# Moving remainders between VectorE and GpSimd, and reordering the start, in a stack of four conditioned layers

**Profiler page.** One profiled execution on the slowest core, in us unless ns is written; L12 is line 12 of the kernel. 1 busy time (PEld: TensorE's weight loads), 2 busy tenths in 40 slices (PEclk: granted clock), 3 DMA queues, 4 the chain that ended last, 5 costly groups with the idle time before them and its releaser, 6 DMA issues.

```text
span 1131.2 us, 28478 instructions
## 1 busy us (share of the span) xinstructions
PE 1105.2 (98%) x6074; PEld 925.7 (82%) x6074; DVE 919.6 (81%) x1355; ACT 776.5 (69%) x1821; POOL 709.6 (63%) x861
## 2 busy tenths in 40 slices
PE   7999999999999999999999999999999999999996
PEld 5778888887788888888788888887888888788885
DVE  7789987878877787788888877778878788888876
ACT  4676767767676676777677667667677677676764
POOL 6689976567655655656656655656565666565563
PEclk9999999999999999999999999999999999999998
DMA  8998979888997998899799889888987999798981
GB/s 293 363 403 314 314 272 353 311 300 310 368 316 276 339 325 304 298 332 346 281 329 367 295 289 346 305 306 325 338 318 276 335 322 350 273 377 299 318 296 74
DMA packets 98135, 355.08 MB, mean 314 GB/s; under 512 B 11936, under 2 KB 12066, under 8 KB 80384
## 3 DMA queue, kind: packets, MB, share of 16 engines
q1 hardware_dynamic: 96624, 352.10, 87.4%
q10 hardware_dynamic: 1296, 0.80, 0.2%
HBM read 318.51 MB, written 34.34 MB: 312 GB/s over the span
## 4 chain that ended last, share of the span: by engine, by line
PE 90%; DMA 3%; DVE 2%; issue 2%; SPq 2%; ACT 1%; DVEq 0%; POOL 0%; POOLq 0%; ACTq 0%
PE ps_mix L1114 10%; PE ps_l L1141 10%; PE ps_l L1103 10%; PE ps_l L1087 9%; PE ps_l L1131 9%; PE ps_l L1135 9%; PE ps_hT L1161 9%; PE ps_l L1098 5%; PE ps_x3T L1151 5%; PE ps_l L1091 5%; PE ps_y L1181 2%; PE ps_y L1184 2%; PE ps_y L1182 2%; DVE w_lo L911 1%; DMA rows<-sample_rows 1%
## 5 line engine op out<-in xcount | busy, mean ns | idle before, releaser
L656 ACT ACTIVATE w_hi<-w_in 128x1024 fp32r<-128x1024 f32 x256 | 270.9, 1059 | 226.8 <-POOL w_in L513 226.8
L911 DVE TENSOR_TENSOR w_lo<-w_in,w_hi 128x1024 fp32r<-128x1024 f32 x256 | 344.1, 1344 | 18.1 <-ACT w_hi L656 16.8
L526 POOL TENSOR_SCALAR var_eps<-square_sum 128x1 f32<-128x1 f32 x128 | 24.4, 190 | 374.7 <-DVE w_lo L911 290.4
L940 DVE TENSOR_TENSOR x<-ps_l,rows 128x512 f32<-128x512 f32 x126 | 87.0, 690 | 114.2 <-PE ps_l L1141 112.7
L702 ACT ACTIVATE x3T<-ps_x3T,minus_bup 128x128 f32<-128x128 f32 x512 | 145.9, 367 | 37.0 <-PE ps_x3T L1151 35.5
L545 POOL TENSOR_TENSOR x_beta<-x,rows 128x512 f32<-128x512 f32 x128 | 168.5, 1316 | 0.0
L513 POOL TENSOR_TENSOR w_in<-w_in,ident 128x512 f32<-128x512 f32 x128 | 165.4, 1292 | 2.0 <-DMA w_in<-W 1.2
L520 POOL TENSOR_TENSOR x_lo<-x_in,x_hi 128x512 fp32r<-128x512 f32 x127 | 163.9, 1291 | 1.0 <-ACT x_hi L632 1.0
L1087 PE MATMUL ps_l<-w_hi,x_hi 128*128 128x512 f32 x512 | 151.2, 417 | 0.0
L1114 PEld LDWEIGHTS ps_mix<-mix,x 128*128 128x128 f32 x1024 | 124.3, 191 | 31.4 <-issue 29.7
L1141 PE MATMUL ps_l<-w_lo,x2T_hi 128*128 128x512 f32 x512 | 139.1, 391 | 6.0 <-DVE w_lo L911 6.0
(11 more groups left out here) (150 smaller groups left out, 1874.2 us busy)
## 6 DMA issues: line engine op xcount, KB each, us to landing
w_in<-W SPq DMA_DIRECT2D x128, 1024.0 KB, 6.4
rows<-sample_rows SPq DMA_DIRECT2D x128, 768.0 KB, 7.0
x_in<-xT SPq DMA_DIRECT2D x128, 256.0 KB, 6.1
w_in<-W SPq DMA_DIRECT2D x128, 256.0 KB, 5.0
out<-yb SPq DMA_DIRECT2D x128, 256.0 KB, 6.6
w_in<-W0T SPq DMA_DIRECT2D x7, 1024.0 KB, 5.1
w_in<-W0T SPq DMA_DIRECT2D x4, 512.0 KB, 5.8
wup_raw<-Wup SPq DMA_DIRECT2D x7, 256.0 KB, 6.1
```

Source lines behind the costliest of these rows:

```text
L656: act.activation(w2_hi[:, halves[n]], w2_in[s % WB][:, halves[n]], ACT.Copy).then_inc(w2_hi_made, 1)
L911: dve.tensor_tensor(w2_lo[:, half], w2_in[s % WB][:, half], w2_hi[:, half].bitcast(fp32), ALU.subtract).then_inc(w2_lo_made, 1)
```

**Timings so far.**

| what | value |
|---|---|
| median of three runs | 1139.03 us (1137.39 to 1139.06) |
| the profiled execution's own time, its span | 1133.95 us, 1131.2 us |
| busy: PE, DVE, ACT, POOL | 1105.2, 919.6, 776.5, 709.6 us |
| PE busy from 0 to 40 us | 2.19, 3.46, 3.75, 3.87, 5.00, 5.00, 4.03, 5.00 us in stretches of 5 us |
| granted clock, 5 to 10, 10 to 15, 15 to 20, 20 to 25 us | 1.00, 0.75, 0.91, 1.00 |
| PE busy from 200 to 1000 us | 794.40 of 800 us |
| first product of L0 (L1087) of successive turns starts at | 60.58, 69.94, 78.49, 87.19, 96.25, 105.33 us |

**Reference program.**

```python
W = weight[subject_id]                                   # L0: 8 subjects, 512 x 512
x = x + einsum('bnh,boh->bno', x, W) + b[subject]
a = amplitudes ** delta_t; ang = frequencies * delta_t   # L1: rotates each pair of tokens
c, s = a * cos(ang), a * sin(ang)
x = x + stack([c * x0 - s * x1, s * x0 + c * x1])
x = x + einsum('bsd,bdh->bsh', x, W[category]) + b       # L2: 64 categories, 512 x 512
h = relu(x @ W1[language] + b1)                          # L3: 9 ids in use, adapter 512 -> 128 -> 512
y = x + h @ W2[language] + b2
x = x + layernorm(y) * gamma[language] + beta[language]
```

**Change tried.**

- The remainders of Wup (wup_lo) are made by GpSimd at the end of turns 3 to 7 and no longer by VectorE in turns 4 to 8.
- GpSimd makes the powers and coefficients of all groups but the first from turn 9 on, and no longer from turn 1 on.
- VectorE makes the remainder of W0 (w0_lo) behind both halves of the remainder of W2 from turn 2 on; from sample 3 on TensorE waits for the mix of the same sample ahead of the products with w0_lo.
- The coefficients of samples 0 and 1 are made by ScalarE in four small operations, and the first diagonal right behind them, ahead of the rounding of x of sample 1. GpSimd's three operations for them are gone.
- In turn 1 ScalarE copies x3T ahead of its other work. TensorE does down(0) ahead of rotate(1), and has 28 dummy matmuls in two groups at the start and not 18.

```diff
@@ -51,7 +51,7 @@
-    COEF_FIRST, COEF_TURN = 24, 8
+    COEF_FIRST, COEF_TURN, COEF_FROM = 24, 8, 9
     coef_groups = [slice(2, 2 + COEF_FIRST)] + \
@@ -153,6 +153,7 @@
         iplaces, isubjects = iplaces.bitcast(i32), isubjects.bitcast(i32)
+        ones_col = stats_cols[:, 39:40]
         idle_col = stats_cols[:, 38:39]
@@ -462,7 +463,8 @@
             pool.memset(eps[:, :], LN_EPS).then_inc(zeroed, 1)
-            pool.wait_ge(zeroed, 4)
+            pool.memset(ones_col, 1.0).then_inc(zeroed, 1)
+            pool.wait_ge(zeroed, 5)
             pool.affine_select(out=ident[:, :], in_=ident[:, :], compare_op=ALU.not_equal, fill=1.0,
@@ -544,6 +546,12 @@
                     .then_inc(x3beta_made, 1)
+
+            def rest_of_wup(n):
+
+                pool.wait_ge(wup_hi_made, n + 1)
+                pool.tensor_tensor(wup_lo[:, wup_parts[n]], wup_sb[:, wup_parts[n]],
+                                   wup_hi[:, wup_parts[n]].bitcast(fp32), ALU.subtract).then_inc(wup_lo_made, 1)
@@ -564,10 +572,6 @@
             fold_early_w0(0, 1)
-            pool.wait_ge(pair_trig_made, 1)
-            pool.tensor_tensor(sin1[:, 0:2], pair_power, pair_trig[:, 0:2], ALU.mult).then_inc(pair_made, 1)
-            pair_link(pool.tensor_tensor(cos1[:, 0:2], pair_power, pair_trig[:, 2:4], ALU.mult))
-            pool.tensor_scalar(cos1[:, 0:2], cos1[:, 0:2], 1.0, None, ALU.add).then_inc(pair_made, 1)
             fold_w2(0)
@@ -597,9 +601,12 @@
                     fold_w0(s + 3)
-                if s < len(coef_groups):
-                    powers(coef_groups[s])
-                    coefficients(coef_groups[s], 2 + s)
+                if FIRST_ROUNDED <= s < FIRST_ROUNDED + len(wup_parts):
+                    rest_of_wup(s - FIRST_ROUNDED)
+                group = s - COEF_FROM + 1
+                if 1 <= group < len(coef_groups):
+                    powers(coef_groups[group])
+                    coefficients(coef_groups[group], 2 + group)
             rest_of_h(LAST)
@@ -703,7 +710,7 @@
-            act.wait_ge(zeroed, 4)
+            act.wait_ge(zeroed, 5)
             act.activation(idle_col, minus_half[:, :], ACT.Sin)
@@ -718,10 +725,16 @@
             act.activation(pair_trig, pair_red, ACT.Sin).then_inc(pair_trig_made, 1)
+            act.wait_ge(pair_trig_made, 1)
+            for n in range(2):
+                act.activation(cos1[:, n:n + 1], pair_trig[:, 2 + n:3 + n], ACT.Identity, bias=ones_col,
+                               scale=pair_power[:, n:n + 1]).then_inc(pair_made, 1)
+                act.activation(sin1[:, n:n + 1], pair_trig[:, n:n + 1], ACT.Copy,
+                               scale=pair_power[:, n:n + 1]).then_inc(pair_made, 1)
+            act.wait_ge(consts_made, 3)
+            act.wait_ge(pair_made, 4)
+            make_diag(0)
             round_x(1)
-            act.wait_ge(consts_made, 3)
-            act.wait_ge(pair_made, 2)
-            make_diag(0)
             act.wait_ge(picks_turned, 1)
@@ -764,6 +777,8 @@
                     round_wup(s - FIRST_ROUNDED)
+                if s == 1:
+                    copy_x3T(s, lang)
                 if s < LAST - 1:
@@ -771,7 +786,8 @@
                     make_diag(s + 2)
-                copy_x3T(s, lang)
+                if s > 1:
+                    copy_x3T(s, lang)
                 if s < LAST:
@@ -878,7 +894,7 @@
                 if s == 0:
-                    dve.wait_ge(pair_made, 2)
+                    dve.wait_ge(pair_made, 4)
                 dve.wait_ge(diag_made, s + 1)
@@ -938,12 +954,6 @@
                 dve.tensor_tensor(x3[s % X3B][:, :], ps_l2[:, :], rows[s % RB][:, bias_of], ALU.add).then_inc(x3_made, 1)
-
-            def rest_of_wup(n):
-
-                dve.wait_ge(wup_hi_made, n + 1)
-                dve.tensor_tensor(wup_lo[:, wup_parts[n]], wup_sb[:, wup_parts[n]],
-                                  wup_hi[:, wup_parts[n]].bitcast(fp32), ALU.subtract).then_inc(wup_lo_made, 1)
@@ -999,11 +1009,12 @@
                 rest_of_x2T(s)
-                if FIRST_ROUNDED < s <= FIRST_ROUNDED + len(wup_parts):
-                    rest_of_wup(s - FIRST_ROUNDED - 1)
-                if s < LAST:
+                if s == 1:
+                    rest_of_w0(s + 1, (0, 1), first)
+                rest_of_w2(s, 1)
+                if 2 <= s < LAST:
+
                     rest_of_w0(s + 1, (1,) if in_two_turns(s + 1) else (0, 1), first)
-                rest_of_w2(s, 1)
                 if s == 1:
@@ -1036,8 +1047,9 @@
             pe.wait_ge(consts_made, 3)
-            stay_busy(6)
-            stay_busy(12)
+            stay_busy(18)
+            pe.wait_ge(onehot_made, 2)
+            stay_busy(10)
             pe.wait_ge(onehot_made, 4)
@@ -1093,10 +1105,11 @@
-
                 for c in range(C // 2, C):
...
                               start=False, stop=False)
+                if s >= 3:
+                    pe.wait_ge(mix_made, s + 1)
                 for c in range(C):
@@ -1194,8 +1207,8 @@
             l0_back(1)
+            down(0)
             rotate(1)
-            down(0)
```

**Effect.** About level: a run takes 0.33% less time than it did.

| | before | after |
|---|---|---|
| median (lowest to highest) of 20 runs each | 1135.94 us (1131.77 to 1139.06) | 1132.39 us (1130.81 to 1133.44) |
| profiled execution, its span | 1133.95 us, 1131.2 us | 1131.62 us, 1129.6 us |

The ratio is 0.9967 with a 95% interval from 0.9957 to 0.9978, a gain of 3.55 us by the medians (1135.94 - 1132.39). The two profiled executions differ by only 2.33 us, or 1.6 us of span, so part of the gain lies in something the profiled execution of before did not suffer from. The spread shrank from 7.3 to 2.6 us. The 1139.03 us of the page before was the median of three runs; 20 runs have a median 3.1 us lower.

The account below looks back on a forecast made before the run. TensorE was taken to bound the kernel from about 45 us to the end. Terms of 1.8, 1.2 and 2.4 us made 5.4 us, cut to 4.5 us for other waits: 1134.5 us, range 1131.5 to 1138.0 us.

Parts of the forecast that it names:

- Wup: VectorE, turns from 87.19 and 96.25 us: without five remainders of 1.22 us they fall back towards 8.55 us, gaining about 1.2 us.
- the start: Before and in the first turns: dummies give full clock, earlier diagonal, down(0) and x3T copy fill TensorE's gaps; 1.8 us.
- W0's remainder: TensorE's 6.0 us of waits for w_lo become shorter waits for mix; 0.4 us at each of six places, 2.4 us.
- strongest way to the other side: GpSimd's subtractions run far slower beside VectorE's work; TensorE stalls 1.3 us in turns 3 to 7, about 1142 us; slower: 0.05.
- The move of the adapter's first product: At the start, down(0) ahead of rotate(1) fills TensorE's 0.97 us gap, for about 0.8 us.
- The earlier diagonal and the clock together: At the start, ten added matmuls give full clock and ScalarE makes the diagonal before 17.12 us; weights still late, 0.5 us.
- The earlier copy of x3T: At the start, it takes about 0.5 us off a 0.82 us wait.

**Why the prediction was right, and where its sum was wrong.**

The prediction was 1134.5 us (from 1131.5 to 1138.0) and a gain of 4.5 us; measured were 1132.39 us and a gain of 3.55 us. The way was right and the size near, but one of its three terms, work for GpSimd instead of VectorE, had the wrong sign, and another, the start, missed most of what it was for. That the sum came near is luck in part: the first was 4.6 us too high (1.2 of gain against 3.4 of loss) and the second too low by some 2 us. The forecast time also stood on a median of three runs, 1139.03 us, where 20 runs gave 1135.94 us.

The main cause of the measured gain is two parts of about equal size, a start that loses less clock and a better order of VectorE's remainders, which outweigh a third that costs as much as either. Undone alone in the changed kernel, the new order of the start is worth 3.5 us (1135.92 against 1132.39 us), W0's remainder behind that of W2 2.9 us (1135.30 us), and the new dummies 0.7 us (1133.07 us); Wup's remainders on GpSimd cost 3.4 us (1128.95 us without it). 3.5 + 2.9 + 0.7 - 3.4 = 3.7 us, against 3.55 us measured; the nearness of that sum proves little, since two parts work against the same loss. The later powers of GpSimd were not tested by themselves. At equal clock little is left: the runs at a mean granted clock of 0.997 and 0.998 have a median of 1132.37 us before (four runs) and 1131.45 us after (15 runs). So about 0.9 us of the gain is a shorter program, in which W0's order and Wup nearly cancel, and the rest goes with the clock.

- **W0's remainder (predicted 2.4 us).** The step was that TensorE's 6.0 us of waiting for the remainder of W2, in turns with a new W0, would shrink because it has other products to do meanwhile, and that the new wait for the mix costs nothing in an ordinary turn. Right, and a little under-sized: with this part undone alone the kernel took 2.9 us more; with it alone, the kernel before gained 2.5 us, and 2.5 us also at the same clock of 0.994. A turn with a new W0 went from 9.79 to 9.38 us, ordinary turns stayed at 8.45 us.

- **Wup (predicted 1.2 us of gain).** The step that failed is that GpSimd gets roughly as much work as it gives away, so that VectorE's relief is free. The amount of work was not the point, its time was. In the turn that begins at 86.55 us, as in its neighbours, GpSimd's subtraction starts (86.19 us) while VectorE makes the first half of W2's remainder and stands until that is done, and then VectorE's second half stands until the subtraction is done: VectorE's operation took 2.83 us and not 1.22 us, GpSimd's 3.42 us, and four turns in a row took 8.91 to 9.47 us, where before the change they took 8.55 to 9.08 us. With Wup put back on VectorE and the powers left where the change has them, those turns took 8.56 to 8.79 us and the kernel 1128.95 us. The prediction's premise fell with it: it had put the 9.06 and 9.08 us of two turns before down to Wup on VectorE, but with Wup still there, and no powers on GpSimd, they took 8.56 and 8.79 us. By the two profiles the collision is not all of the 3.4 us: between the starts for samples 2 and 10 it costs 1.4 us, since the faster kernel waits elsewhere for its rows (0.74 and 1.55 us for a DMA), and 1.1 us are pauses of VectorE, told below. The Trainium skill, in "SBUF — State Buffer", section "Who interferes with whom", says that a VectorE instruction with two inputs in SBUF contends with a GpSimd instruction that reads SBUF, and that the one issued second waits until the first has finished. The trace agrees: VectorE's remainder ended 1.08 us behind the end of GpSimd's subtraction. The prediction had this as its strongest way to the other side, with 1.3 us lost in each of five turns and 1142 us in the end; the four turns lost 1.6 us together against before, where GpSimd's powers had already made them long.

- **The start (predicted 1.8 us).** Three sizes were read from gaps of one profile. The move of the adapter's first product gave 0.91 us, as predicted (0.8). The earlier diagonal and the clock together gave 0.18 us and not 0.5, since GpSimd's fold of W2 now ran beside VectorE's remainder of the first W0 and made the pair take 3.45 us where it had taken 2.35: the same collision again. None of it is the diagonal's: with the old order put back and the new dummies kept, the diagonal was made at 16.83 and not at 15.32 us, the pair took 2.35 us, and the first rotation still started 0.10 us earlier, at 18.40 us. The earlier copy of x3T (0.5 us predicted) gave 1.09 us in its own turn and 1.07 us went back in the next. That makes about 1.1 us in the profiles, of the 1.8 us. What the step missed is that the profiled execution before was one with little loss of clock: runs of the kernel before at a clock of 0.993 took 1136.88 to 1138.86 us, those at 0.997 and 0.998 took 1132.10 to 1132.49 us. The new start, order and dummies together, keeps 35 of 38 runs at 0.996 to 0.998; with both parts old it is 13 of 64 runs, with the new dummies alone 14 of 24, with the new order alone 10 of 12. Put back alone, the old order took 1135.92 us and again had runs at 0.993, of 1137.03 to 1138.30 us; it ran on another chip than the kernel with the new dummies alone, which has the same start and no run below 0.994, so the size of 3.5 us is uncertain. The parts do not add up here: by the medians the dummies are worth 2.5 us in the kernel before (interval of the ratio up to 1.0001) and 0.7 us in the changed one (within the noise), as both parts work against the same loss. On that loss the Trainium skill, in "TensorE: Matmul & The Clock Gate", section "What's actually happening", says that the throttled clock is the default and activity releases it; the traces agree in two cases: the 0.51 from 12.5 to 15 us in the kernel before came behind 2.79 us without work, and with W0's order alone changed the 0.50 from 20 to 25 us came behind 2.82 us of idling. A third looks different: with the old dummies alone put back the 0.50 from 27.5 to 30 us came while TensorE had been fully busy since 20 us.

What stays open: which idle stretch ends in a loss of clock. With the new dummies alone TensorE was busy 1.24 and 1.65 us in the two stretches from 15 to 20 us and then ran at 0.57; in the changed kernel it was busy 1.23 and 1.67 us and stayed at 1.00. Nor was it tried to end the collision at the start alone, by holding GpSimd's fold of W2 (at 14.30 us) back until the remainder of W0 is made and keeping the early diagonal, or to move the powers alone.

**What to carry to other kernels.**

Before work is moved from VectorE to GpSimd to relieve the former, look at what VectorE does in the very microseconds in which GpSimd would do it: here 1.2 us of VectorE's work, moved beside another two-input operation of VectorE, came back as 1.6 us of standing still. A wait that moves behind work the engine has to do anyway was a plain gain here, and its size can be read from the waits (6.0 us in seven places gave 2.5 to 2.9 us). And where the kernel's times spread over several us, one profile shows one draw: compare the mean clock of the runs before a gap's price is taken from it.

**What was not expected of the hardware.**

- GpSimd's and VectorE's subtractions exclude each other in both directions. The GpSimd subtraction that began at 86.19 us, 0.53 us behind one of VectorE's, took 3.42 us; the one that began at 58.06 us, 0.5 us ahead of VectorE's operation, took 2.37 us, and VectorE's took 2.95 us. Timeline of the changed kernel:

```profile
58.06 2.37 POOL L553 TENSOR_TENSOR wup_sb<-wup_sb,wup_hi 128x1024 fp32r<-128x1024 f32 x1
...
58.56 2.95 DVE L927 TENSOR_TENSOR w_lo<-w_in,w_hi 128x1024 fp32r<-128x1024 f32 x1
```

- VectorE pauses for about 0.4 us once in some 272 us. In the kernel before the pause fell between x2T_lo and w_lo, at 432.67 and 705.74 us, and cost nothing. After the change it falls ahead of the x that TensorE waits for, and each costs a turn about 0.36 us (8.81 against 8.45 us, in the turns that follow the starts of L0 for samples 34, 66 and 98). Two of the three in the timeline after the change:

```profile
318.36 0.69 DVE L937 TENSOR_TENSOR x<-ps_l,b_sb 128x512 f32<-128x512 f32 x1 [0.45 <-PE ps_l L1116]
...
589.99 0.69 DVE L937 TENSOR_TENSOR x<-ps_l,b_sb 128x512 f32<-128x512 f32 x1 [0.44 <-PE ps_l L1116]
```

The kernels with Wup's five operations on GpSimd have these long turns (three experiments and the change), and the kernel before and the three experiments with them on VectorE have not. That is 1.1 us of the 3.4 us which Wup's move costs; that five instructions fewer on VectorE shift the pauses is argued from this and not shown.
